# The second bias of each expert tile, as one product of a one-hot column with a table of parts

## The chip, the cores and the metric

One core of one Trainium2 chip runs the kernel. Its engines are named as in the profile: PE (TensorE, matmuls; PEld is its weight load), DVE (VectorE), ACT (ScalarE), POOL (GpSimd) and SP (SyncE, which only issues transfers). The metric is device time in microseconds (us), the median of the runs.

## The reference, cut to what matters

4096 rows of 128 values go through a graph layer (a dense product with a 4096 x 4096 matrix) and then through a layer of 64 experts, of which each row uses two:

```
x = x + gnn(layernorm(x), adj, kernel, bias, beta)
logits = z @ Wr + br                  # z = layernorm(x)
top2, gates = top_k(logits, 2), softmax of the two
for e in 64 experts:
    h = relu(z @ W1[e] + b1[e])       # 128 -> 256
    y = h @ W2[e] + b2[e]             # 256 -> 128
    out += gate[:, e] * y
x = x + out
```

The change is about `b2[e]`, the bias of the second product.

## The kernel before, in words

**The first part** (0 to about 242 us) streams the matrix through a ring and multiplies it on PE, in ten groups of row tiles: seven of four tiles, one of two, and two of one tile. For each group the rows are normalised, routed to experts, and scattered by POOL into a list of rows per expert in the chip's main memory (`dispatch`). Most chunks of the matrix are split into a high and a low part (`adj_high`, made by ACT, `adj_low`, made by DVE), so that PE can multiply them as float32r, which takes one product where float32 is written as two (the trace shows two MATMUL entries for one float32 product, and one for a float32r product).

**The expert part** (about 242 to 367 us) works on tiles of 128 rows, each of one expert. 92 tiles run here, the last two of them only because tiles are handled in fours. A tile `t` has slot `s = t % 8`; eight tiles are an octet, and octets from the second on run in a loop on each engine (`Fori`), with their index in a register. For one tile:

- SP (slots 0 to 3) or ACT (slots 4 to 7) issues two loads: the weights of the expert (`w_sb`, from `w_pack`) and the rows (`xin`). The loads of the next octet's slots 4 to 7 stand in ACT's queue behind the copies of this octet's slots 4 to 7. Once per octet each of the two reads the start rows of four tiles from a table into registers (`load_starts`); ACT does it between the last copy of one octet and the first of the next.
- PE turns the rows (`turn_x`, L1190, one entry), DVE copies them out (`copy_xt`, L966), PE multiplies with W1 (`up`, L1196, four entries), and DVE adds b1 and takes the maximum with 0 (`relu`, L976, two instructions; ahead of them L971 makes the rows' destinations `ans`).
- PE computes the answer (`down`): first b2 is put into the bank by a product of the bias column, broadcast over 128 columns, with the identity (L1207, two entries), then the two halves of W2 are added (L1210, four entries).
- ACT copies the answer to `y_sb` (`copy_y`, L707), and POOL scatters its 128 rows into `y_tok` by an indirect transfer (`scatter_answers`, L593).

The order on PE is, in each step, `turn_x` of tile t+3, `down` of t, `up` of t+2. Four banks hold answers (`DEEP`), so `down(t)` waits for `copy_y(t-4)`. Before a tile's `ans` is written again, DVE waits until the scatter of the tile eight before it has landed (`y_out[s]`).

The list of tiles is made in two goes. 16 early tiles (`EARLY`) are listed by DVE while the first part still runs (`list_early`); the rest is listed by DVE between its steps for the first octet (`list_counts`, `list_totals`, `list_experts`, `list_starts`, `list_to_tables`), with PE turning the lists around.

**The end** (367 us on): SP waits for the scatters, loads the answers back, ACT and DVE weight and add them, and SP stores the result.

Of the kernel before, what the change touches and what calls it, by code (L numbers as in the profile page):

```python
# [16 lines left out]
P = 128  # L17
N = 4096
D = 128
H = 256  # L20
E = 64
K = 2
EPS = 1e-5
HC = H // P
# [19 lines left out]
B1_COL = H + HC * D  # L44
B2_COL = B1_COL + HC
WCOLS = B2_COL + 1
QUAD = 4
SLOTS = 8
# [130 lines left out]

def program(nc, x, adj_t, gnn_w, gnn_b, beta, wr, br, w_pack, out):  # L180
    rows = nc.dram_tensor("dispatched_rows", [E * EXPERT_ROWS, ROW], F32).ap()
    y_tok = nc.dram_tensor("expert_answers", [N * K, D], F32).ap()
    with ExitStack() as ctx:
        def sb(name, shape, dt=F32):
            return ctx.enter_context(nc.sbuf_tensor(name, shape, dt))

        def sem(name):
            return ctx.enter_context(nc.semaphore(name))
# [37 lines left out]
        ones_f = sb("ones_f", [P, P])  # L226
        iota_e = sb("iota_e", [P, E])
        iota_back = sb("iota_back", [P, 1])
# [118 lines left out]
        early_list_turned = sem("early_list_turned")  # L347
        early_table_ready = sem("early_table_ready")
        total_done = sem("total_done")
        list_ready = sem("list_ready")  # L350
# [85 lines left out]
        def _(sp):  # L436
# [35 lines left out]
            for g in range(1, GROUPS):  # L472
                for k in range(chunks_of(g)):
                    load_chunk(g, k)
                    for _ in range(PADS[g - 1][k] if g <= len(PADS) else 0):
                        start = padded // PAD_BLOCKS % 2 * E
                        sp.dma_start(blocks[:, padded:padded + PAD_BLOCKS],
                                     pad_rows[start:start + E, None, :].to_broadcast([E, PAD_BLOCKS, PAD_RUN * ROW])).then_inc(prefilled, 16)
                        padded += PAD_BLOCKS
            assert padded == P // PAD_RUN  # L480

# [41 lines left out]
        def _(pool):  # L523
# [16 lines left out]
                               pattern=[[-1, P]], channel_multiplier=1)  # L540
            pool.iota(iota_e[:], [[1, E]], base=0, channel_multiplier=0, allow_small_or_imprecise_dtypes=True)
            pool.iota(iota_back[:], [[0, 1]], base=-P, channel_multiplier=1, allow_small_or_imprecise_dtypes=True)
            pool.iota(iota_part[:], [[0, 1]], base=0, channel_multiplier=1, allow_small_or_imprecise_dtypes=True)
            pool.iota(answer_tab[:], [[K, TILES], [1, K]], base=0, channel_multiplier=TILES * K,
# [67 lines left out]
        def _(act):  # L612
# [64 lines left out]
            for g in range(1, FULL + 1):  # L677
                copy_agg(g - 1)
                round_chunk(g, 3)
                root(g - 1)  # L680
                round_chunk(g, 4)
                normalise(g - 1)
                round_chunk(g, 5)
                copy_z1t(g - 1)
                round_chunk(g, 6)
                for k in range(PARTS):
                    if g < FULL:
                        round_chunk(g + 1, k)
            for g in range(FULL, GROUPS):
# [6 lines left out]
                copy_z1t(g)  # L696
            act.wait_ge(early_table_ready, 1)
            act.wait_ge(diff_ready, 1)
            nc.scalar.activation(ex[:], diff[:], ACT.Exp).then_inc(ex_ready, 1)

            act.sem_inc(y_ready, DEEP)

            def copy_y(turn, s):


                act.wait_ge(down_done, turn * SLOTS + (s + 1 + DEEP))
                nc.scalar.copy(y_sb[:, s, :], down_ps[down_bank(turn, s)][:, 0:D]).then_inc(y_ready, 1)  # L707

            starts = load_starts(ACTIVATION, early_table, SLOTS + SP_SLOTS, SLOTS - SP_SLOTS)
            for s in range(SLOTS):  # L710
                copy_y(0, s)
                if s >= SP_SLOTS:
                    load_tile(act, starts[s - SP_SLOTS], s)
            act.wait_ge(table_ready, 1)
            quads = quads_in_use(act)
            wait_all_scattered(act)
# [26 lines left out]
        def _(dve):  # L743
# [108 lines left out]
            def list_early():  # L852
# [13 lines left out]
                v.tensor_reduce(expert, past[:], AX_X, ALU.add)  # L866
                own.after(v.tensor_reduce(first, lw[:], AX_X, ALU.max))
                own.after(v.tensor_scalar(wanted, iota_part[:], first, float(P), ALU.subtract, ALU.mult))
                own.after(v.scalar_tensor_tensor(out=start_row, in0=expert, scalar=float(EXPERT_ROWS), in1=wanted,
# [4 lines left out]
            for g in range(1, FULL + 1):  # L874
                residual(g - 1)
                low_part(g, 3)
                shifts(g - 1)
                low_part(g, 4)
                low_part(g, 5)
                low_part(g, 6)  # L880
                add_diag(g)
                choose(g - 1)
                if g < FULL:
                    low_part(g + 1, 0)
                place(g - 1)
                if g < FULL:
                    low_part(g + 1, 1)
                    low_part(g + 1, 2)
# [36 lines left out]

            def list_experts():
                v.tensor_reduce(first, lw[:], AX_X, ALU.max)
                v.scalar_tensor_tensor(out=own_handled[:], in0=iota_e[:], scalar=expert, in1=handled[:], op0=ALU.is_equal, op1=ALU.mult)
                own.after(v.scalar_tensor_tensor(out=own_spare[:], in0=iota_e[:], scalar=expert, in1=spare[:], op0=ALU.is_equal, op1=ALU.mult))
                v.tensor_reduce(latest, own_spare[:], AX_X, ALU.add)  # L930
                own.after(v.tensor_reduce(held, own_handled[:], AX_X, ALU.add))
# [88 lines left out]
        def _(pe):  # L1020
# [179 lines left out]
            def down(turn, s):  # L1200
# [65 lines left out]
```

## Time and profile before

| | |
|---|---|
| median of 3 runs | 396.62 us (394.02 to 397.06) |
| the profiled execution | 392.57 us, of which 390.7 us are the span of the profile |
| PE busy | 340.7 us (87%), weight load 282.1 us |
| DVE busy | 301.3 us (77%) |
| POOL busy | 218.9 us (56%) |
| ACT busy | 165.5 us (42%) |

The busy time of an engine leaves out its register instructions, its waits and its issuing of transfers. The profiled execution is 4.05 us shorter than the median of the three runs.

### The profile page before, as it was taken

The numbers are of one execution on the slowest core, as the hardware profiler recorded it, in microseconds if no ns is written. First come the engines' busy times: TensorE is split into PE (matmuls) and PEld (weight loads), VectorE is DVE, ScalarE is ACT, GpSimd is POOL, SyncE is SP. The second block draws the span as 40 slices with busy tenths as digits, with TensorE's granted clock in tenths as the row PEclk, the third lists the DMA queues.
The fourth block names the chain that finished last, engine by engine and source line by source line (L and its number), as shares of the span: only waits on it lengthen the run. The fifth ranks groups of instructions, "written<-read, shape, count | busy, mean of one in ns | idle before, by whom it ended". The sixth has DMA issues, their size and how long they took to land.

```text
span 390.7 us, 8569 instructions
## 1 busy us (share of the span) xinstructions
PE 340.7 (87%) x2076; PEld 282.1 (72%) x2076; DVE 301.3 (77%) x924; ACT 165.5 (42%) x267; POOL 218.9 (56%) x219
## 2 busy tenths in 40 slices
PE   5899899897999999999998993899999999999300
PEld 1345685784886877868878982899999999999200
DVE  3779879879989899899895754986777776777177
ACT  2576575556673864756633213111222211222163
POOL 4360003038887857848575673547777777777500
PEclk9999999999999999999999997899999999999955
DMA  8999999998996997969968055589999999996197
GB/s 299 357 426 390 346 423 404 354 428 324 409 375 252 420 365 282 421 227 406 404 248 331 31 164 177 163 237 302 299 298 295 309 305 278 290 294 204 32 374 266
DMA packets 45561, 119.28 MB, mean 305 GB/s; under 512 B 7641, under 2 KB 19566, under 8 KB 37346
## 3 DMA queue, kind: packets, MB, share of 16 engines
q1 hardware_dynamic: 29090, 97.21, 66.7%
q10 hardware_dynamic: 11520, 13.26, 11.4%
q0 software_dynamic: 4928, 8.54, 6.0%
q8 instruction: 10, 0.16, 0.2%
q14 instruction: 13, 0.11, 0.1%
HBM read 104.02 MB, written 16.65 MB: 309 GB/s over the span
## 4 chain that ended last, share of the span: by engine, by line
PE 38%; DVE 29%; DMA 18%; ACT 8%; issue 4%; SPq 3%; DVEq 0%; POOLq 0%; POOL 0%; ACTq 0%
DVE adj_low L778 14%; DMA adj_ring<-adj_t 14%; PE bank L1196 9%; PE bank L1074 7%; PE bank_pair L1210 5%; PE bank L1210 4%; ACT adj_high L649 4%; ACT payload L664 3%; PE bank L1190 3%; PE bank_pair L1207 2%; PE bank L1207 2%; DVE x_sb L1012 2%; DMA expert_answers<-adj_ring,ans 2%; DVE adj_ring L814 1%; DVE x_sb L789 1%
## 5 line engine op out<-in xcount | busy, mean ns | idle before, releaser
L778 DVE TENSOR_TENSOR adj_low<-adj_ring,adj_high 128x2048 fp32r<-128x2048 f32 x47 | 107.0, 2286 | 16.0 <-ACT adj_high L649 15.9
L585 POOL DMA_INDIRECT dispatched_rows<-payload,slot x64 | 91.5, 1430 | 48.4 <-DMA dispatched_rows<-pad_rows 18.3
L649 ACT CAST adj_high<-adj_ring 128x2048 fp32r<-128x2048 f32 x47 | 89.5, 1906 | 53.5 <-DMA adj_ring<-adj_t 32.2
L593 POOL DMA_INDIRECT expert_answers<-adj_ring,ans x90 | 88.4, 983 | 34.5 <-ACT adj_ring L707 17.7
L1088 PE MATMUL bank<-adj_high,z_hi 128*128 128x512 f32 (+1 forms) x200 | 79.5, 401 | 1.0 <-ACT adj_high L649 1.0
L1089 PE MATMUL bank<-adj_high,z_lo 128*128 128x512 f32 (+1 forms) x200 | 74.8, 378 | 0.0
L1074 PE MATMUL bank<-adj_ring,z_sb 128*128 128x128 f32 (+2 forms) x240 | 63.5, 414 | 5.1 <-DVE z_sb L764 3.8
L976 DVE TENSOR_SCALAR adj_ring<-bank,adj_ring 128x128 f32<-128x128 f32 x184 | 56.0, 346 | 12.1 <-PE bank L1196 9.8
L1196 PE MATMUL bank<-xt_sb,adj_ring 128*128 128x128 f32 x368 | 57.2, 279 | 0.2 <-DVE xt_sb L966 0.2
L1074 PEld LDWEIGHTS bank<-adj_ring,z_sb 128*128 128x128 f32 x240 | 35.7, 191 | 25.9 <-issue 22.0
L1092 PE MATMUL bank<-adj_low,z_hi 128*128 128x512 f32 (+1 forms) x200 | 50.7, 378 | 0.2 <-DVE adj_low L778 0.2
L1196 PEld LDWEIGHTS bank<-xt_sb,adj_ring 128*128 128x128 f32 x368 | 49.4, 195 | 0.6 <-DVE xt_sb L966 0.6
L1088 PEld LDWEIGHTS bank<-adj_high,z_hi 128*128 128x128 f32 x200 | 37.7, 189 | 9.0 <-issue 1.7
L1089 PEld LDWEIGHTS bank<-adj_high,z_lo 128*128 128x128 f32 x200 | 37.7, 189 | 7.8 <-issue 1.7
L1092 PEld LDWEIGHTS bank<-adj_low,z_hi 128*128 128x128 f32 x200 | 36.0, 188 | 7.7 <-DVE adj_low L778 0.6
L571 POOL TENSOR_TENSOR more<-mask 128x128 bf16<-128x128 bf16 x7 | 12.5, 1789 | 49.4 <-DVE mask L831 49.3
L707 ACT COPY adj_ring<-bank_pair 128x128 f32<-128x128 f32 x47 | 11.6, 267 | 60.3 <-PE bank_pair L1210 56.2
L1210 PE MATMUL bank_pair<-adj_ring 128*128 128x128 f32 x188 | 29.8, 282 | 0.5 <-DVE adj_ring L976 0.4
L971 DVE TENSOR_TENSOR ans<-adj_ring,skip_tab 128x1 int32<-128x1 f32 x92 | 14.6, 158 | 18.3 <-DMA expert_answers<-adj_ring,ans 14.7
L1210 PE MATMUL bank<-adj_ring 128*128 128x128 f32 x180 | 27.9, 277 | 0.2 <-DVE adj_ring L976 0.2
L707 ACT COPY adj_ring<-bank 128x128 f32<-128x128 f32 x45 | 12.0, 266 | 37.1 <-PE bank L1210 34.0
L1190 PE MATMUL bank<-ident,adj_ring 128*128 128x128 f32 x92 | 25.9, 284 | 1.5 <-DVEq L960 0.9
(155 smaller groups left out, 419.9 us busy)
## 6 DMA issues: line engine op xcount, KB each, us to landing
adj_ring<-adj_t SPq DMA_DIRECT2D x64, 1024.0 KB, 9.0
adj_ring<-w_pack SPq DMA_DIRECT2D x52, 257.5 KB
adj_ring<-w_pack ACTq DMA_DIRECT2D x40, 257.5 KB
dispatched_rows<-pad_rows SPq DMA_DIRECT2D x8, 528.0 KB, 11.6
adj_ring<-expert_answers SPq DMA_DIRECT2D x8, 512.0 KB, 6.5
adj_ring<-dispatched_rows SPq DMA_DIRECT2D x52, 66.0 KB
adj_ring<-dispatched_rows ACTq DMA_DIRECT2D x40, 66.0 KB
out<-x_sb SPq DMA_DIRECT2D x8, 256.0 KB, 4.1
```

The lines of the kernel that those rows point to most:

```text
L585: pool.indirect_dma_start(rows, bass.IndirectOffsetOnAxis(ap=slot[:, b, t, k:k + 1], axis=0), payload[:, b, t, k, :], None).then_inc(scatt ...
L593: pool.indirect_dma_start(y_tok, bass.IndirectOffsetOnAxis(ap=ans[:, s:s + 1], axis=0), y_sb[:, s, :], None, bounds_check=N * K - 1, oob_i ...
L649: nc.scalar.copy(high[:, m % PARTS], adj_sb[:, slot_of(g, k)]).then_inc(hi_ready, 1)
L778: v.tensor_tensor(low[:, m % PARTS], adj_sb[:, slot_of(g, k)], high[:, m % PARTS].bitcast(F32), ALU.subtract).then_inc(lo_ready, 1)
L976: last = v.tensor_scalar(h_sb[:, s % DEEP, c, :], up_ps[s % 2][:, c * P:(c + 1) * P], w_sb[:, s, B1_COL + c:B1_COL + c + 1], 0.0, ALU.add, ...
L1074: last = mm(agg_ps[g % 2][:, 0:TILES_OF[g] * P], z_sb[:, j, :], chunk[:, u, :], start=(k + u == 0), stop=(k + 1 == chunks_of(g) and u + 1 ...
L1088: mm(agg, z_hi[:, first + u, :], high_part[:, u, :], start=(k + u == 0), stop=False)
L1089: mm(agg, z_lo[:, first + u, :], high_part[:, u, :], start=False, stop=False)
L1092: last = mm(agg, z_hi[:, first + u, :], low_part[:, u, :], start=False, stop=False)
L1190: nc.tensor.transpose(xt_ps[s % 2][:, 0:P], xin[:, s, 0:D], ident[:]).then_inc(x_turned, 1)
L1196: last = mm(up_ps[s % 2][:, c * P:(c + 1) * P], w_sb[:, s, c * P:(c + 1) * P], xt_sb[:, s % 2, :], start=True, stop=True)
L1210: last = mm(y, h_sb[:, s % DEEP, c, :], w_sb[:, s, H + c * D:H + (c + 1) * D], start=False, stop=(c == HC - 1))
```

## The change

The bias no longer travels with an expert's weights (`w_pack` has 514 columns where it had 515). Instead a table `b2_parts` of 128 rows is made once: rows 0 to 63 hold the 64 biases rounded to float32r, rows 64 to 127 what the rounding left. For each tile a column `of_tile` has a 1 in row e and in row 64+e. One float32r product of that column, broadcast over 128 columns, with the table gives the bias for all 128 rows of the tile. The columns come from `chosen`, in which column t belongs to tile t; ACT copies column t to `of_tile` two tiles ahead of its copy of the answers (`AHEAD`), as float32r, and PE waits for it.

```
-                mm(y, w_sb[:, s, B2_COL:B2_COL + 1].to_broadcast([P, P]), ident[:], start=True, stop=False)
+                pe.wait_ge(chosen_copied, turn * SLOTS + (s + 1))
+                mm(y, of_tile[:, s:s + 1].to_broadcast([P, P]), b2_parts[:], start=True, stop=False)
...
+            for s in range(AHEAD):
+                nc.scalar.copy(of_tile[:, s:s + 1], chosen[:, s:s + 1]).then_inc(chosen_copied, 1)
+            def copy_chosen(tile, s):
+                nc.scalar.copy(of_tile[:, s:s + 1], chosen[:, bass.ds(tile, 1)]).then_inc(chosen_copied, 1)
             def copy_y(turn, s):
+                copy_chosen(turn * SLOTS + (s + AHEAD), (s + AHEAD) % SLOTS)
                 act.wait_ge(down_done, turn * SLOTS + (s + 1 + DEEP))
                 nc.scalar.copy(y_sb[:, s, :], down_ps[down_bank(turn, s)][:, 0:D]).then_inc(y_ready, 1)
...
             act.wait_ge(table_ready, 1)
+            act.wait_ge(rest_chosen_ready, 1)
...
+                if g == 2:                                   # SP: load the 64 biases twice
+                    for half in range(2):
+                        sp.dma_start(b2_in[half * E:(half + 1) * E, :], b2).then_inc(b2_landed, 16)
...
+                if g == 3:                                   # ACT
+                    act.wait_ge(b2_landed, 2 * 16)
+                    nc.scalar.copy(b2_parts[:], b2_in[:]).then_inc(b2_high_ready, 1)
...
+                if g == 4:                                   # DVE
+                    dve.wait_ge(b2_high_ready, 1)
+                    v.tensor_tensor(b2_parts[E:P, :], b2_in[E:P, :], b2_parts[E:P, :].bitcast(F32), ALU.subtract).then_inc(b2_ready, 1)
...
+                v.tensor_scalar(own_expert[:], iota_twice[:], expert, None, ALU.is_equal)   # DVE, list_early
+                dve.wait_ge(early_chosen_turned, 1)                                         # DVE, list_experts
+                v.tensor_scalar(own_expert[:], iota_twice[:], expert, None, ALU.is_equal)
...
+            pe.wait_ge(early_table_ready, 1)                 # PE, after the last router
+            nc.tensor.transpose(early_ps[:, E + P:E + 2 * P], own_expert[:], ident[:]).then_inc(early_chosen_turned, 1)
             ranks(GROUPS - 1)
+            pe.wait_ge(b2_ready, 1)
+            pe.wait_ge(chosen_ready, 1)
...
+            act.wait_ge(early_chosen_turned, 1)              # ACT, before the exponentials
+            nc.scalar.copy(chosen[:, 0:EARLY], early_ps[:, E + P:E + P + EARLY]).then_inc(chosen_ready, 1)
...
                     nc.tensor.transpose(last_ps[0:3, 0:P], lst[:], ident[:])
+                    nc.tensor.transpose(last_ps[:, 2 * P:3 * P], own_expert[:], ident[:])   # PE, s == 4
...
                 v.tensor_copy(table[:], last_ps[0:3, 0:P]).then_inc(table_ready, 1)
+                v.tensor_copy(chosen[:, EARLY:EARLY + P], last_ps[:, 2 * P:3 * P]).then_inc(rest_chosen_ready, 1)
```

POOL's `iota_e` becomes the first half of `iota_twice` (128 values where there were 64), and POOL clears the last two columns of `chosen`.

## Rows read from the trace of the kernel before

**Rows 1.** Busy time by stretch: each engine, then clock, DMA share, GB/s.

```profile
0.00:220.00 220.00, 204.83 (x932) 151.14 (x933) 183.59 (x416) 125.70 (x129) 114.69 (x110) 1.00 0.88 351
...
242.00:262.00 20.00, 18.53 (x132) 16.87 (x133) 16.33 (x84) 4.08 (x12) 9.84 (x10) 0.88 0.63 178
...
302.00:322.00 20.00, 20.00 (x178) 19.74 (x177) 14.90 (x65) 4.16 (x18) 15.12 (x17) 1.00 0.98 311
```

**Rows 2.** One line's instructions: the scatter L593, 262 to 366 us.

```profile
L593 POOL DMA_INDIRECT expert_answers<-adj_ring,ans x81: 981/982/991, 262.6 to 365.7; - x81
...
  issue: 14.9, 49
...
  DVE ans L971: 14.7, 34
```

**Rows 3.** Timeline of POOL, and the end of the chain of waits.

```profile
262.56 0.98 POOL L593 DMA_INDIRECT expert_answers<-adj_ring,ans  x1 [2.56 <-ACT adj_ring L707]
...
367.04 0.98 POOL L593 DMA_INDIRECT expert_answers<-adj_ring,ans  x1 [0.31 <-issue]
...
367.04 2.21 DMA expert_answers<-adj_ring,ans
```

**Rows 4.** Timeline of PE over one tile: start, us, line, count.

```profile
305.08 0.27 PE L1190 MATMUL bank<-ident,adj_ring 128*128 128x128 f32 x1
305.19 0.39 PE L1207 MATMUL bank_pair<-ident,adj_ring 128*128 128x128 f32 x2
305.42 0.61 PE L1210 MATMUL bank_pair<-adj_ring 128*128 128x128 f32 x4
305.86 0.61 PE L1196 MATMUL bank<-xt_sb,adj_ring 128*128 128x128 f32 x4
306.31 0.27 PE L1190 MATMUL bank<-ident,adj_ring 128*128 128x128 f32 x1
```

**Rows 5.** PE with other widths (timelines), and weight loads of float32r and bfloat16.

```profile
222.57 0.61 PE L1049 MATMUL bank<-wr_sb,z1t 128*128 128x64 f32 x4
...
223.02 0.44 PE L1074 MATMUL bank<-adj_ring,z_sb 128*128 128x128 f32 x2
...
199.95 0.28 PE L1088 MATMUL bank<-adj_high,z_hi 128*128 128x256 f32 x1
200.07 0.28 PE L1089 MATMUL bank<-adj_high,z_lo 128*128 128x256 f32 x1
...
L1092 PEld LDWEIGHTS bank<-adj_low,z_hi 128*128 128x128 f32 x200 | 36.0, 188 | 7.7 <-DVE adj_low L778 0.6
...
226.99 0.10 PEld L1059 LDWEIGHTS bank<-seen,ones_b 128*128 128x128 bf16 x1
```

**Rows 6.** Timeline of one octet on ACT, with one weight load of PE.

```profile
281.37 0.30 PEld L1207 LDWEIGHTS bank<-ident,adj_ring 128*128 128x128 f32 x2
...
281.86 0.43 ACT L707 COPY adj_ring<-bank_pair 128x128 f32<-128x128 f32 x2 [2.92 <-PE bank_pair L1210]
282.35 0.27 ACT L707 COPY adj_ring<-bank 128x128 f32<-128x128 f32 x1
...
284.80 0.27 ACT L707 COPY adj_ring<-bank_pair 128x128 f32<-128x128 f32 x1 [0.96 <-PE bank_pair L1210]
...
286.03 0.27 ACT L707 COPY adj_ring<-bank_pair 128x128 f32<-128x128 f32 x1 [0.96 <-issue]
...
286.71 0.34 ACTq L390 DMA_DIRECT2D adj_ring<-dispatched_rows  x1
...
288.48 0.27 ACT L707 COPY adj_ring<-bank 128x128 f32<-128x128 f32 x1 [0.96 <-PE bank L1210]
...
291.66 0.43 ACT L707 COPY adj_ring<-bank_pair 128x128 f32<-128x128 f32 x2 [2.92 <-PE bank_pair L1210]
```

**Rows 7.** Groups by line and form: the nearest prices for the added small instructions.

```profile
L692 ACT CAST early_table<-bank 1x16 int32<-1x16 f32 x1 | 0.2, 162 | 2.7 <-PE bank L1120 2.7
...
L944 DVE TENSOR_SCALAR again_diag<-ident,again 128x128 f32<-128x128 f32 x1 | 0.3, 287 | 0.0
```

More of the change, by code:

```diff
@@ L44 @@
 B1_COL = H + HC * D
-B2_COL = B1_COL + HC
-WCOLS = B2_COL + 1
+WCOLS = B1_COL + HC
+AHEAD = 2
 QUAD = 4
@@ L177, in after, with program @@
         self.eng.wait_ge(self.sem, self.n)
-def program(nc, x, adj_t, gnn_w, gnn_b, beta, wr, br, w_pack, out):
+def program(nc, x, adj_t, gnn_w, gnn_b, beta, wr, br, w_pack, b2, out):
     rows = nc.dram_tensor("dispatched_rows", [E * EXPERT_ROWS, ROW], F32).ap()
@@ L226, in program @@
         ones_f = sb("ones_f", [P, P])
-        iota_e = sb("iota_e", [P, E])
+        iota_twice = sb("iota_twice", [P, 2, E])
+        iota_e = iota_twice[:, 0, :]
+        b2_in = sb("b2_in", [P, D])
+        b2_parts = sb("b2_parts", [P, D], F32R)
+        own_expert = sb("own_expert", [P, 2, E])
+        chosen = sb("chosen", [P, EARLY + P + AHEAD])
+        of_tile = sb("of_tile", [P, SLOTS], F32R)
         iota_back = sb("iota_back", [P, 1])
@@ L348, in program @@
         early_table_ready = sem("early_table_ready")
+        b2_landed = sem("b2_landed")
+        b2_high_ready = sem("b2_high_ready")
+        b2_ready = sem("b2_ready")
+        early_chosen_turned = sem("early_chosen_turned")
+        chosen_turned = sem("chosen_turned")
+        chosen_ready = sem("chosen_ready")
+        chosen_copied = sem("chosen_copied")
+        rest_chosen_ready = sem("rest_chosen_ready")
         total_done = sem("total_done")
@@ L540, in _ @@
                                pattern=[[-1, P]], channel_multiplier=1)
-            pool.iota(iota_e[:], [[1, E]], base=0, channel_multiplier=0, allow_small_or_imprecise_dtypes=True)
+            pool.iota(iota_twice[:], [[0, 2], [1, E]], base=0, channel_multiplier=0, allow_small_or_imprecise_dtypes=True)
             pool.iota(iota_back[:], [[0, 1]], base=-P, channel_multiplier=1, allow_small_or_imprecise_dtypes=True)
+            pool.memset(chosen[:, EARLY + P:], 0.0)
             pool.iota(iota_part[:], [[0, 1]], base=0, channel_multiplier=1, allow_small_or_imprecise_dtypes=True)
@@ L701, in _ @@
             act.sem_inc(y_ready, DEEP)
+            act.wait_ge(chosen_ready, 1)
+            for s in range(AHEAD):
+                nc.scalar.copy(of_tile[:, s:s + 1], chosen[:, s:s + 1]).then_inc(chosen_copied, 1)
+            def copy_chosen(tile, s):
+                nc.scalar.copy(of_tile[:, s:s + 1], chosen[:, bass.ds(tile, 1)]).then_inc(chosen_copied, 1)
             def copy_y(turn, s):
+                copy_chosen(turn * SLOTS + (s + AHEAD), (s + AHEAD) % SLOTS)
                 act.wait_ge(down_done, turn * SLOTS + (s + 1 + DEEP))
@@ L926, in list_experts @@
             def list_experts():
+                dve.wait_ge(early_chosen_turned, 1)
+                v.tensor_scalar(own_expert[:], iota_twice[:], expert, None, ALU.is_equal)
                 v.tensor_reduce(first, lw[:], AX_X, ALU.max)
-                v.scalar_tensor_tensor(out=own_handled[:], in0=iota_e[:], scalar=expert, in1=handled[:], op0=ALU.is_equal, op1=ALU.mult)
-                own.after(v.scalar_tensor_tensor(out=own_spare[:], in0=iota_e[:], scalar=expert, in1=spare[:], op0=ALU.is_equal, op1=ALU.mult))
+                v.scalar_tensor_tensor(out=own_handled[:], in0=iota_e, scalar=expert, in1=handled[:], op0=ALU.is_equal, op1=ALU.mult)
+                own.after(v.scalar_tensor_tensor(out=own_spare[:], in0=iota_e, scalar=expert, in1=spare[:], op0=ALU.is_equal, op1=ALU.mult))
                 v.tensor_reduce(latest, own_spare[:], AX_X, ALU.add)
@@ L1252 @@
     b1 = a(L0_ffn_b1).reshape(E, HC, P).transpose(0, 2, 1)
-    b2 = a(L0_ffn_b2).reshape(E, P, 1)
     arrays = {
@@ L1256 @@
         "beta": a(L0_gnn_beta).reshape(P, TILES), "wr": a(L0_ffn_Wr), "br": a(L0_ffn_br),
-        "w_pack": np.concatenate([w1, w2, b1, b2], axis=2),
+        "w_pack": np.concatenate([w1, w2, b1], axis=2), "b2": a(L0_ffn_b2),
     }
```

## The prediction

> **What bounds the kernel now.** I read the busy time by stretch first, to see what kind of stage the change touches. The first 220 us are a mixture of PE, DVE and DMA [rows 1]; the change adds only single small instructions there. The per-tile edit lies in the expert part. There PE looks like the bound: in 302 to 322 us it is busy for all of 20.00 us, while POOL is at 15.12 of 20 us and the DMA share is 0.98 [rows 1].
>
> The second view, the instructions of one line, says otherwise. The 81 scatters of L593 between 262 and 366 us start at 262.6 (first) and 365.7 (last), which is 103.1 us for 80 steps, or 1.289 us each [rows 2]. Each is busy 0.982 us, and what is left, 0.30 us, is "issue": POOL waiting for nothing [rows 2]. So POOL's 76% is a full engine, one scatter after another. The timeline gives the two ends: POOL waits 2.56 us for ACT ahead of the scatter of tile 8 at 262.56, and the last one starts at 367.04 [rows 3]. Those are 81 steps, 104.48 us, 1.290 each: from tile 8 on POOL hardly waits. The chain then goes from the landing of that last scatter to the loads of the answers. The chain of waits prints mostly PE lines for this part, but PE's row for one tile is shorter: 305.08 to 306.31 for eleven entries, 1.23 us, 0.1118 each [rows 4]. PE is ahead, and it is the scatters that hold it back: DVE waited 14.7 us, 34 times, for a landed scatter before it could write `ans` [rows 2].
>
> So the end of the expert part is: start of the scatter of tile 8, plus 81 times 1.29, unless some other engine becomes slower than 1.29 us per tile, or 10.31 us per octet (8 x 1.289).
>
> **The change, part by part.**
>
> *The product.* Two entries of 0.1118 us go, one float32r entry with 128 columns comes. No row shows that form. From below: 64-column float32 entries also start 0.1125 us apart (222.57 to 223.02 for four), although they have half of the columns, and 256-column float32r entries start 0.12 us apart [rows 5]. So an entry has a floor of about 0.11 us from its weight load, whatever its width up to there. From above: the two float32 entries, 0.224 us, if a narrow float32r product runs through the array as slowly as a float32 one. I take 0.112, since the float32r rows with twice the columns are already at it. PE's tile is then 1.118 us (0.112 saved, 92 tiles: 10.3 us of PE time), or 1.23 at the upper bound. None of it is on the path while POOL needs 1.289.
>
> The weight load of float32r takes 188 ns in the rows, that of bfloat16 0.10 us [rows 5]. The Trainium skill (TensorE: Matmul & The Clock Gate, Weight-path perf modes) says that the fast weight load is on for 128 weights of any type but FP32, which would let the float32r load be short as well. By that rule the product could cost about 0.06 us and PE's tile 1.07. The float32r rows here speak against it, and with POOL as the bound it would not move the sum.
>
> *The copy of a column on ACT, and the new wait on PE.* This is the part that can cost. ACT gains one 128 x 1 copy per tile; the nearest row is the 1 x 16 copy with 162 ns [rows 7], and up to 0.27 (the 128 x 128 copy, rows 6) from above. I take 0.16 to 0.20, and another 0.1 us of its queue for the register address, an estimate from the 0.3 us in which POOL's queue handles its own wait, move and issue [rows 2]. What matters is where these stand. ACT's octet [rows 6] reads: first copy at 281.86; it has been late (the second follows at once, two copies in 0.43 us); then at PE's pace; from 284.80 on each copy is followed by two loads to issue, so that a tile takes ACT at least from 286.03 to 287.05 plus the dispatch of the next copy, about 1.13 us; and between the last copy (288.48) and the next octet's first (291.66) it needs 3.18 us, for two loads, the loop and the reading of the start rows. 281.86 to 291.66 is 9.80 us, exactly eight PE tiles of 1.225, and less than POOL's 10.31.
>
> In the changed kernel the column of slot 2 is copied by the step of slot 0, which is behind the reading of the start rows. PE's `down` of slot 2 now waits for that; before, it was slot 4 that first needed a copy of the new octet (four banks). So a loop closes over ACT and PE. From the point T where ACT is through with the start rows: column copy, signal and start of the product, 0.30; the product and the four W2 entries up to ACT's copy, 0.98 before (281.37 to 282.35, rows 6) less 0.11, 0.87; two more tiles of PE, 2.24: ACT copies slot 4 at T+3.41. Then three tiles at ACT's own pace, 1.13 plus the new column copy. Its address (0.1) and its share of the engine (0.07 to 0.16, the pace at which the two late copies follow each other) make that 1.30, or 3.90: slot 7 at T+7.31. Plus 3.18: 10.49 us per octet, against POOL's 10.31. The bounds: 1.20 us per tile and hence 10.19, or 1.36 and 10.67. I take 10.49, so POOL waits 0.18 us per octet. The reading of start rows stands in the octets from tile 8 to tile 72, eight periods; after that POOL runs on at its own pace. Eight times 0.18 is 1.4 us; bounds 0 and 2.9.
>
> PE's added wait instruction itself is hidden in its queue. Behind the waiting `down` stand `up` of t+2 and `turn_x` of t+4, and for these DVE waits; DVE is busy 14.90 of 20 us [rows 1] and catches up.
>
> *Before the loop.* The two own_expert instructions and the copy out of the bank are 128 x 128 on DVE, 287 ns as L944 [rows 7], about 0.26 each at the pace of a full queue. The one in `list_early` and PE's early turn lie where those engines wait for others: nothing. The early `chosen` copy on ACT is ahead of the wait for the last group: nothing. Without that cover each would be 0.3. The one in `list_experts` lies in the DVE queue ahead of the list that PE waits for, in a stretch with 16.33 of 20 us DVE busy [rows 1]: 0.26. Against it, PE saves about 0.2 on tile 0, where part of the stretch runs at the half clock (mean granted 0.88 of 2.4 GHz, so some of it at 1.2). The copy to `chosen` is mostly hidden, 0 to 0.26, take 0.1. Ahead of tile 8 ACT has its column copy behind the start rows, 0.30. Tile 8's scatter starts 0.26 - 0.2 + 0.1 + 0.30 = 0.46 us later; bounds 0 and 0.9. PE's further turn is paid for by the shorter products around it.
>
> *In the first part.* A 128 x 128 copy on ACT (0.27), a subtraction on DVE (0.2), two 32 KB loads. DVE and ACT take turns on the path there; 0.2, bounds 0 and 0.6. POOL's longer iota and the memset: 0.1 at a point where everybody waits for the first chunks. Four bytes less per row of weights: nothing.
>
> *Sum.* 0.2 + 0.46 + 1.4 = 2.1 us. On the profiled execution's 392.57 that is 394.7, on the median of 396.62 it is 398.7, 0.5% more. The profiled execution lies 1% under the median, and about 1%, 4 us, is also what a measurement of this kernel can tell from no change.
>
> **The rivals.**
>
> *Rival A, ACT's loop stays under POOL's 10.31.* For it: the lower bound 10.19. Only 0.66 us is added: 397.3.
>
> *Rival B, slower: the loop over ACT's start rows and the column two tiles ahead is the bound by more than noise.* Everything turns on its period. It costs from 10.31 on, and with 0.66 us spent elsewhere it passes 1% (3.97 us) at 10.31 + 3.31/8 = 10.72. It gets there if the narrow float32r product takes 0.224: the first product 0.11 longer, two tiles 0.22 longer, 10.82 per octet, 4.1 + 0.66 = 4.8 us, 401.4. It gets nearly there if the column copy with its register address costs ACT 0.23 (upper bound, 10.67). With both, 11.0 and 6.2 us, 402.8. For it: no row shows either form. Against it: the float32r rows at 256 columns. That the product saves nothing, so that the change does not do what it says, is the same case.
>
> *Rival C, faster: PE is the bound.* Then 92 x 0.112 = 10.3 us go: 386.3. For it: PE has no idle time in the loop. Against it: POOL's even 1.289 with 0.30 of issue, and DVE's waits for landed scatters. The Trainium skill (Perfetto Trace Analysis, Identifying the Most-Contended Engine) says to take the engine with the highest occupancy, for PE its weight-load share, and to optimise it first. By that rule it is PE (19.74 of 20 us against POOL's 15.12), and the result would be this rival. I give it little, for a queue that never waits is full at 76% too.
>
> **How the numbers follow.** The forecast (398.7, from 397.9 to 400.2) has 0.42, rival A 0.22, rival B 0.27, rival C 0.05, and 0.04 is for what I have not seen, half to each side. Slower by over 1% is B and a share of the unseen, 0.28; faster by over 1% is C and its share, 0.06; within 1% is the rest, 0.66. The range reaches from below A, with the spread of the runs, to the single-cause end of B: 395 to 402.8.
>
> **What would show it.** Right: scatters 1.289 apart within an octet, a gap of POOL of some tenths at the first tile of each octet, named ACT; one float32r entry for the bias of some 0.11 us of pace; PE idle ahead of that product in the third tile of each octet, released by ACT's column copy; ACT's octets some 10.5 us long. Wrong in A's direction: no such gap. In B's: the bias entry followed by the next after 0.2 us or more, octets of 10.7 us and above. In C's: scatters closer than 1.289. A change in the first part of over 1 us would also make the forecast wrong.

## The result, and the profile after

The change makes the kernel slower by 0.7%: 397.69 us (393.81 to 400.15, 12 runs) against 394.57 us (393.34 to 397.06, 12 runs), ratio 1.0073, 95% interval 1.0046 to 1.0101. A second series of the same kernel gave 398.39 us against 394.84, 1.0061 (1.0027 to 1.0096). The ratios leave out executions more than 1.5% longer than the fastest of their kernel, here the longest of the twelve. The profile recorded with the change is of that longest execution (400.15 us, span 398.3), so the rows below are, where nothing else is said, from a second profile of the changed kernel, with a span of 395.0 us.

First the busy time by stretch, with the columns of [rows 1] (this line from the recorded profile):

```profile
302.00:322.00 20.00, 18.01 (x155) 17.43 (x155) 13.78 (x62) 5.25 (x31) 14.56 (x15) 1.00 0.97 295
```

PE was busy for all of 20 us [rows 1] and now has 2 us free, ACT has gone from 4.16 to 5.25, and POOL, at 14.56, is no busier. Second, the line of the new product and that of the column copies:

```profile
L1248 PE MATMUL bank_pair<-b_parts,of_tile x41: 296/306/307, 261.8 to 365.4; 128*128 128x128 f32 x41
L1248 PEld LDWEIGHTS bank_pair<-b_parts,of_tile x40: 185/190/190, 262.9 to 365.3; 128*128 128x128 f32 x40
...
  ACT of_tile L730: 7.8, 8
```

```profile
L730 ACTq FUSED_REGOPS  x81: 37/43/65, 264.0 to 365.7; - x81
L730 ACT CAST of_tile<-chosen x81: 191/193/203, 264.1 to 365.8; 128x1 fp32r x81
```

One entry per tile stands where two stood [rows 4]; its weight load is 190 ns; PE waits eight times for ACT's column, 7.8 us together, once per octet. A column copy is 193 ns busy. Third, PE around that wait, and one octet of ACT, to be read beside [rows 4, 6]:

```profile
305.40 0.27 PE L1230 MATMUL bank<-ident,adj_ring 128*128 128x128 f32 x1
306.65 0.29 PE L1248 MATMUL bank<-b_parts,of_tile 128*128 128x128 f32 x1 [0.98 <-ACT of_tile L730]
...
307.73 0.27 PE L1230 MATMUL bank<-ident,adj_ring 128*128 128x128 f32 x1
...
308.85 0.27 PE L1230 MATMUL bank<-ident,adj_ring 128*128 128x128 f32 x1
```

```profile
296.01 0.19 ACT L730 CAST of_tile<-chosen 128x1 fp32r x1 [2.90 <-issue]
296.11 0.26 ACT L735 COPY adj_ring<-bank_pair 128x128 f32<-128x128 f32 x1
...
297.18 0.27 ACT L735 COPY adj_ring<-bank 128x128 f32<-128x128 f32 x1 [0.46 <-PE bank L1251]
...
299.41 0.27 ACT L735 COPY adj_ring<-bank_pair 128x128 f32<-128x128 f32 x1 [0.76 <-PE bank_pair L1251]
...
303.15 0.26 ACT L735 COPY adj_ring<-bank 128x128 f32<-128x128 f32 x1
...
306.32 0.19 ACT L730 CAST of_tile<-chosen 128x1 fp32r x1 [2.91 <-issue]
```

A tile that does not wait takes PE 1.12 us (307.73 to 308.85; 1.23 before). The octet of ACT reads from column copy to column copy: 1.17 us to the copy of slot 2's answer, 2.23 to slot 4's, 3.74 to slot 7's, 3.17 to the next octet's first column: 10.31 us. Fourth, POOL, where two pauses stand out in what is from tile 8 on else an even 1.28 to 1.36:

```profile
274.37 0.98 POOL L611 DMA_INDIRECT expert_answers<-adj_ring,ans  x1 [0.30 <-issue]
276.54 0.98 POOL L611 DMA_INDIRECT expert_answers<-adj_ring,ans  x1 [1.19 <-ACT adj_ring L735]
...
317.83 0.98 POOL L611 DMA_INDIRECT expert_answers<-adj_ring,ans  x1 [0.31 <-issue]
319.92 0.99 POOL L611 DMA_INDIRECT expert_answers<-adj_ring,ans  x1 [1.11 <-ACT adj_ring L735]
```

They are the scatters of tile 16 (2.17 us after its forerunner) and of tile 49 (2.09). And last, the chain of waits of the recorded profile, 284 to 289 us, whose like before ran through PE:

```profile
284.69 0.34 ACTq L401
285.19 0.34 ACTq L404
...
286.31 0.32 ACTq L389
...
288.00 0.30 PE bank L1248
288.30 0.50 PE bank L1251 x4
288.79 0.45 PE bank L1236 x4
```

The chain now goes eight times, once per octet from tile 16 on, through ACT's queue (the issues of loads L401 and L404, the reading of the start rows L389) into the bias product.

### The profile page after: what moved, and what is told of

Same layout as the page of the kernel before. It is cut to its first block, busy times and chain, and to the rows that moved or that the text cites. A ratio compares the mean times of both kernels' runs of the same rounds, so it can differ in the third digit from the quotient of the medians.

```text
span 398.3 us, 8667 instructions
## 1 busy us (share of the span) xinstructions
PE 336.3 (84%) x1986; PEld 275.0 (69%) x1986; DVE 301.1 (76%) x928; ACT 175.2 (44%) x363; POOL 219.5 (55%) x220
## 3 DMA queue, kind: packets, MB, share of 16 engines
q10 hardware_dynamic: 11520, 13.24, 11.1%
## 4 chain that ended last, share of the span: by engine, by line
DVE 35%; PE 27%; ACTq 10%; DMA 9%; ACT 9%; issue 8%; SPq 2%; POOLq 0%; POOL 0%; DVEq 0%
DVE adj_low L807 17%; PE bank L1110 9%; DMA adj_ring<-adj_t 6%; PE bank L1236 5%; ACT adj_high L667 4%; ACTq L404 4%; PE bank L1251 3%; ACTq L401 3%; ACT payload L682 3%; PE bank_pair L1251 3%; ACTq L389 2%; DVE x_sb L1048 2%; DMA x_sb<-x 2%; DVE x_sb L818 2%; DVE adj_ring L843 1%
## 5 line engine op out<-in xcount | busy, mean ns | idle before, releaser
L603 POOL DMA_INDIRECT dispatched_rows<-payload,slot x64 | 89.6, 1399 | 48.3 <-DMA dispatched_rows<-pad_rows 17.7
L1110 PE MATMUL bank<-adj_ring,z_sb 128*128 128x128 f32 (+2 forms) x240 | 65.3, 424 | 4.4 <-DVE z_sb L793 4.4
L1110 PEld LDWEIGHTS bank<-adj_ring,z_sb 128*128 128x128 f32 x240 | 36.8, 195 | 25.9 <-issue 24.5
L1128 PE MATMUL bank<-adj_low,z_hi 128*128 128x512 f32 (+1 forms) x200 | 51.5, 382 | 0.7 <-DVE adj_low L807 0.7
L730 ACT CAST of_tile<-chosen 128x1 fp32r (+1 forms) x92 | 17.8, 194 | 58.0 <-issue 58.0
L1251 PE MATMUL bank_pair<-adj_ring 128*128 128x128 f32 x188 | 32.2, 294 | 1.5 <-DVE adj_ring L1012 1.4
L1251 PE MATMUL bank<-adj_ring 128*128 128x128 f32 x180 | 29.8, 288 | 0.1
L1251 PEld LDWEIGHTS bank_pair<-adj_ring 128*128 128x128 f32 x188 | 25.1, 194 | 2.2 <-DVE adj_ring L1012 2.2
L1002 DVE COPY xt_sb<-bank 128x128 f32<-128x128 f32 x92 | 25.6, 279 | 0.8 <-PE bank L1230 0.8
```

Source lines behind the costliest of these rows:

```text
L603: pool.indirect_dma_start(rows, bass.IndirectOffsetOnAxis(ap=slot[:, b, t, k:k + 1], axis=0), payload[:, b, t, k, :], None).then_inc(scatt ...
L1110: last = mm(agg_ps[g % 2][:, 0:TILES_OF[g] * P], z_sb[:, j, :], chunk[:, u, :], start=(k + u == 0), stop=(k + 1 == chunks_of(g) and u + 1 ...
L1128: last = mm(agg, z_hi[:, first + u, :], low_part[:, u, :], start=False, stop=False)
L1251: last = mm(y, h_sb[:, s % DEEP, c, :], w_sb[:, s, H + c * D:H + (c + 1) * D], start=False, stop=(c == HC - 1))
```

## The experiments

All times are medians beside runs of the kernel before on the same chip. From the traces I took four numbers of each kernel: the start of the first turn of rows (the end of the first part), the time from there to the scatter of tile 8, the time from that to the last scatter ("the loop"), and the median period of ACT's octets from tile 16 to 80. Each of the four is read from one execution. Where POOL holds the others back, single periods scatter (9.6 to 11.0 us with columns four ahead) and their mean is near POOL's pace, so there the median says no more than that ACT is not the bound.

| kernel | time, before (us) | ratio (95%) | expert part starts | to tile 8 | loop | ACT period |
|---|---|---|---|---|---|---|
| before | 394.57 | 1 | 242.03 | 20.52 | 104.48 | 10.02 |
| before, again | 394.57, 394.74 | 1.0000 (0.9972 to 1.0028) | 244.77 | 20.15 | 104.87 | 9.91 |
| the change | 397.69, 394.57 | 1.0073 (1.0046 to 1.0101) | 246.38 | 20.13 | 107.02 | 10.33 |
| the change, again | 398.39, 394.84 | 1.0061 (1.0027 to 1.0096) | 244.89 | 20.47 | 106.05 | 10.30 |
| columns 4 ahead | 395.91, 394.84 | 1.0028 (1.0000 to 1.0055) | 244.50 | 20.72 | 105.25 | 9.84 |
| preparation only | 395.75, 394.84 | 1.0016 (0.9989 to 1.0043) | 245.16 | 20.83 | 105.07 | 9.91 |
| fixed columns | 396.81, 394.84 | 1.0055 (1.0029 to 1.0081) | 245.91 | 20.39 | 105.19 | 9.88 |
| late biases | 395.83, 394.74 | 1.0037 (1.0012 to 1.0061) | 242.24 | 20.39 | 105.90 | 10.32 |
| columns 1 ahead | 409.47, 394.74 | 1.0367 (1.0318 to 1.0415) | 244.44 | 20.27 | 117.85 | 11.43 |
| 4 ahead, late biases | 394.72, 394.74 | 1.0010 (0.9977 to 1.0042) | 243.82 | 20.58 | 104.88 | 10.09 |
| before, lighter scatter | 393.33, 394.41 | 0.9972 (0.9943 to 1.0001) | 242.13 | 20.03 | 101.67 | 9.80 |
| change, lighter scatter | 397.10, 394.41 | 1.0067 (1.0034 to 1.0101) | 244.64 | 20.13 | 104.84 | 10.30 |
| 4 ahead, late, lighter | 392.00, 394.41 | 0.9942 (0.9907 to 0.9977) | 243.93 | 20.28 | 101.36 | 9.54 |
| early loads, late table | 396.88, 394.41 | 1.0056 (1.0032 to 1.0080) | 243.42 | 20.17 | 107.97 | 10.31 |

**The change once more, no edit.**

> The changed kernel once more, for a second profile. The recorded profile of the change is the longest of its twelve executions, and 4.45 us of its 7.6 us lie before the expert part. If these belong to the change, this profile shows them too (first turn of rows at 246 us); if they are scatter between executions, it starts the expert part at 242 to 244 us. Both readings: the eight periods of ACT from tile 8 on are 10.3 us long, and the scatter of the first tile of an octet comes with a gap of 1.29 to 1.35 us or more. Time against the kernel before: +2 to +4 us.

The expert part starts at 244.89, between the two readings. The gaps and periods are as expected; the time is 2.4 us over before by the ratio. Some 1.5 us of the recorded profile's length are scatter between executions of the first part. The pause ahead of tile 16 (2.17) and the one ahead of tile 49 (2.09) were not in the expectation.

**Columns four tiles ahead.**

```
-AHEAD = 2
+AHEAD = 4
```

> Columns copied four tiles ahead instead of two: PE no longer waits for a column at slot 2 of each octet, all else is the same, ACT has as much to do. If the loop over ACT's start rows costs the time, the periods of ACT fall to about 10.0 us until POOL holds them back, PE has no wait for of_tile, and the time is 1 to 2.5 us under the change. If the cost is ACT's added work or the preparation, the time stays within 0.5 us of the change.

```profile
DVE ans L1007 <- DMA expert_answers<-adj_ring,ans: 20.0, 37, 1.5
POOL expert_answers L611 <- issue: 18.3, 60, 0.3
```

These are lines of its totals of waits. The wait of PE for of_tile is gone from them, ACT's period is 9.84, and what DVE now waits for is POOL's landed scatters, 20.0 us (14.7 in [rows 2], 7.8 in the changed kernel). The loop is 105.25, and the ratio 1.0028 against 1.0073 and 1.0061: 1.5 us less, in the expected range. The intervals of the ratios overlap, so the times alone would not settle it; the loops (105.25 against 107.02 and 106.05) point the same way. With as many column copies, made earlier, the loop is only 0.6 us over the mean of the two of before.

**Preparation only.**

```
-                copy_chosen(turn * SLOTS + (s + AHEAD), (s + AHEAD) % SLOTS)
...
-                pe.wait_ge(chosen_copied, turn * SLOTS + (s + 1))
-                mm(y, of_tile[:, s:s + 1].to_broadcast([P, P]), b2_parts[:], start=True, stop=False)
+                mm(y, w_sb[:, s, B2_COL:B2_COL + 1].to_broadcast([P, P]), ident[:], start=True, stop=False)
```

> All preparation of the change (table of parts, columns, the further turns and copies), but each tile's bias is still the product with the identity, and no column is copied in the loop. If the preparation costs what the change costs, +2 to +3 us over the kernel before; by my sum it is +0.2 in the first part and up to +0.4 at tile 8, so +0.2 to +1.

0.6 us by the ratio, interval -0.4 to 1.7: my sum holds. What the whole change costs is more than the preparation by the first series of the change (from 1.0046); the interval of the second (from 1.0027) overlaps.

**Fixed columns.**

```
-            for s in range(AHEAD):
+            for s in range(SLOTS):
                 nc.scalar.copy(of_tile[:, s:s + 1], chosen[:, s:s + 1]).then_inc(chosen_copied, 1)
...
-                copy_chosen(turn * SLOTS + (s + AHEAD), (s + AHEAD) % SLOTS)
...
-                pe.wait_ge(chosen_copied, turn * SLOTS + (s + 1))
+                if isinstance(turn, int) and turn == 0 and s == 0:
+                    pe.wait_ge(chosen_copied, SLOTS)
```

> The new product, but with eight columns copied once before the loop and used for all tiles (the bias of the first eight tiles' experts stands for every tile's). PE saves its 0.11 us per tile and ACT gets nothing to do. If PE bounded the expert part, -8 to -10 us against the kernel before; if POOL does, within 1 us of the kernel before plus the preparation, with scatters 1.289 us apart throughout.

The columns of the first eight tiles stand for those of all 92, so this kernel leaves out the right bias of the rest. PE's saving is here in full, and neither ACT nor PE has anything added in the loop. Nothing is gained: the loop takes 105.19 us. That settles rival C. The time is 2.2 us above before, more than the "plus the preparation" that I expected (0.6), by intervals that just overlap (1.0029 to 1.0081 and 0.9989 to 1.0043). I have no cause for the median. The profile shows none in the loop, but one in the first part of the execution it was taken of: between the products of the third and fourth group lie 27.20 us, where all thirteen other profiles have 25.55 to 25.59. PE had stood idle for 2.66 us there, and its granted clock then was the lower of its two levels (0.50, which is 1.2 GHz), with products 0.43 us apart instead of 0.23 (columns as in [rows 1], the clock third from the end):

```profile
98.80:102.20 3.40, 3.36 (x12) 3.12 (x13) 2.96 (x6) 0.00 (x0) 2.83 (x4) 0.50 1.01 425
```

**The kernel before once more, no edit.**

> The kernel before once more, for a second profile to set the others against. If the 2.6 to 4.5 us by which all kernels with the preparation begin the expert part later belong to the preparation, this profile begins it at 242 us again, has 27.8 us between the products of the second and the third group (all others had 29.1 to 29.6), and a gap of under 1.6 us ahead of the scatter of tile 16 (the others 1.84 to 3.0). If they are scatter between executions, these numbers lie among the others'. Time ratio 1.00.

This took something away from me. The expert part starts at 244.77, as late as in the changed kernels, and the interval between the second and third group is 29.54 us, though it has no added loads. Only the gap ahead of tile 16 came as expected, 1.69. So neither a start at 244 nor a 29 us interval is a mark of the change. The clock differs as well: in the first profile of this kernel (242.03) and in that of late biases (242.24) PE has the full clock from 4 to 239 us, in this one it is at 0.50 from 9.6 to 13.0, from 43.7 to 47.1 and, inside that interval, from 94.9 to 98.3 us. It is not the whole of the scatter: 4 ahead, late, lighter has 29.21 us with neither the early loads nor a lower clock there.

**Late biases.** Loads behind the last matrix load, the table made ahead of the last group's `copy_agg` and `residual`.

```
-                if g == 2:
+                if g == GROUPS - 1:
                     for half in range(2):
                         sp.dma_start(b2_in[half * E:(half + 1) * E, :], b2).then_inc(b2_landed, 16)
```

> The change, but the two loads of the biases stand at the end of SP's matrix loads instead of amid them, and the table is made by ACT and DVE ahead of the last group. In all profiles with the preparation these two loads held SP's queue for 1.7 to 3 us at 75 us, where the transfers are full, and the interval between the second and the third group's products was 1.4 us longer than before. If that is their doing, the interval falls back to 27.8 us and the time is 1 to 2 us under the change; if not, it stays at 29 and the time is that of the change.

1.0037 against 1.0067 (mean of the two series): 1.2 us less, by intervals that overlap; interval between the groups 27.64. After the run before it, that interval proves little. One thing in the first part is sharp, though. From the fourth group on (some 125 us) the products of the groups of four tiles are 25.85 to 25.89 us apart, but between the fifth and sixth group's products it took 26.42 or 26.43 in every profile that makes the table early, and 25.87 to 25.89 in every other. The changed kernel shows why:

```profile
145.41 0.43 DVE L860 TENSOR_TENSOR mask<-hot 128x256 bf16<-128x256 f32 x1
145.87 0.29 DVE L915 TENSOR_TENSOR b_parts<-b_in,b_parts 64x128 fp32r<-64x128 f32 x1
146.19 2.40 DVE L807 TENSOR_TENSOR adj_low<-adj_ring,adj_high 128x2048 fp32r<-128x2048 f32 x1
```

and the kernel before, second profile:

```profile
145.94 0.43 DVE L831 TENSOR_TENSOR mask<-hot 128x256 bf16<-128x256 f32 x1
146.29 2.28 DVE L778 TENSOR_TENSOR adj_low<-adj_ring,adj_high 128x2048 fp32r<-128x2048 f32 x1
```

From the mask to the next chunk are 0.78 us against 0.35, and that chunk takes 2.40 against 2.28: together the 0.55 us. The chain of waits of both kernels lies on DVE from 143 to 176 us but for some 4 us on ACT. In that stretch this DVE instruction is paid for in full, and more.

**Columns one tile ahead.**

```
-AHEAD = 2
+AHEAD = 1
```

> Columns copied one tile ahead: the loop over ACT closes one PE tile earlier, at slot 1. With the loop as the cause, ACT's periods grow from 10.3 by one PE tile of 1.11 to about 11.4 us, the scatter of every octet's first tile has a gap of about 2.4 us, and the time is 7 to 9 us over the change. If the wait for the column is not what sets the period, the time is that of the change.

```profile
299.07 0.19 ACT L730 CAST of_tile<-chosen 128x1 fp32r x1 [2.90 <-issue]
299.17 0.26 ACT L735 COPY adj_ring<-bank_pair 128x128 f32<-128x128 f32 x1
...
300.85 0.27 ACT L735 COPY adj_ring<-bank_pair 128x128 f32<-128x128 f32 x1 [1.33 <-PE bank_pair L1251]
...
302.92 0.27 ACT L735 COPY adj_ring<-bank 128x128 f32<-128x128 f32 x1 [1.71 <-PE bank L1251]
```

The period is 11.43, as worked out, and the first scatter of most octets comes with a gap of 2.3 to 3.0. The loop is 117.85 us, 11.1 longer than the mean of the four loops with two columns ahead (106.74). Eight times 1.12 are nine of them. Two octets took 13.0 and 13.1 us, 1.6 more than the others; the rows show one, with slots 1 and 2 waiting 1.33 and 1.71 for PE. In both, PE had stood idle for 1.6 us for ACT's column, and its granted clock then was 0.50:

```profile
295.90:299.30 3.40, 1.79 (x13) 1.30 (x12) 1.91 (x9) 0.51 (x4) 2.33 (x3) 1.00 0.92 283
299.30:302.70 3.40, 3.30 (x15) 3.33 (x16) 0.87 (x4) 0.57 (x4) 1.72 (x2) 0.50 0.57 158
...
347.10:350.50 3.40, 3.40 (x18) 3.40 (x17) 0.87 (x4) 0.71 (x4) 1.96 (x2) 0.50 0.54 158
```

The four entries of L1251 took 1.16 us there (299.65) where they take 0.66 at the full clock (303.33). The time is 11.9 us over the change by the ratios, more than the 7 to 9 expected; the lower clock is a part of that which the expectation did not have.

**Four ahead and late biases.** Both edits.

> Both together: columns four tiles ahead and the late loads of the biases. If the two causes add, the time is that of the kernel before within 0.5 us, and not below it, since POOL's 1.289 us per tile stay. Below it by over 1 us would mean that PE's saved product is worth something after all.

0.4 us over before, interval -0.9 to 1.7. As expected the cost is gone, within the noise, and there is no gain; the interval of late biases alone (1.0012 to 1.0061) overlaps.

**Three kernels with a lighter scatter.** The kernel before, the change, and the one with both remedies each scatter 64 rows of a tile instead of 128 and read rows of x back at the end in place of the answers.

```
-                pool.indirect_dma_start(y_tok, bass.IndirectOffsetOnAxis(ap=ans[:, s:s + 1], axis=0),
-                                        y_sb[:, s, :], None, bounds_check=N * K - 1,
+                pool.indirect_dma_start(y_tok, bass.IndirectOffsetOnAxis(ap=ans[0:P // 2, s:s + 1], axis=0),
+                                        y_sb[0:P // 2, s, :], None, bounds_check=N * K - 1,
...
-                sp.dma_start(y_in[:, c * OUT_CH:(c + 1) * OUT_CH], answers[:, c * OUT_CH:(c + 1) * OUT_CH]).then_inc(y_back[c], 16)
+                for k in range(K):
+                    sp.dma_start(y_in[:, c * OUT_CH:(c + 1) * OUT_CH, k], x_tiles[:, c * OUT_CH:(c + 1) * OUT_CH]).then_inc(y_back[c], 16)
```

> The kernel before with a scatter of 64 of each tile's 128 rows, and rows of x in place of the answers read back at the end, so that POOL has less than PE to do per tile. If POOL was the bound, PE's 1.226 us per tile become it: ACT's periods 9.8 us, first copy of tile 8 to that of tile 88 in 98 us, and the time 4 to 6 us under the kernel before. If PE was the bound all along, nothing changes.

> The change with the same lighter scatter. If the loop over ACT sets 10.3 us per octet whatever POOL does, its periods stay at 10.3 and it gains nothing against the change, so that it is 5 to 7 us slower than the kernel before with the lighter scatter. If ACT's 10.3 us were only POOL's pace handed back, they fall to 9 to 9.8 us and this is no slower than that one.

> Columns four tiles ahead, late loads of the biases, and the lighter scatter: neither POOL nor the loop over ACT in the way. If PE's saved product is worth its 0.11 us per tile once nothing else binds, the periods fall to 8.9 us and the time is 6 to 8 us under the kernel before with the lighter scatter. If the transfers, busy for 0.95 to 1.0 already, are the next bound, the periods stay at 9.4 to 9.8 us and it gains 0 to 3 us.

The scatter's line, kernel before and change:

```profile
L594 POOL DMA_INDIRECT expert_answers<-adj_ring,ans x82: 902/907/917, 262.2 to 363.8; - x82
...
  ACT adj_ring L708: 19.7, 46
```

```profile
L612 POOL DMA_INDIRECT expert_answers<-adj_ring,ans x80: 902/907/911, 261.4 to 366.0; - x80
```

Half of the rows make a scatter only 8% shorter: 0.907 us where it was 0.982, 1.212 with its issue, 9.70 per octet. The pace fell by 0.077 us with the 0.075 of the instruction, so instruction and issue set it. That is a small step, yet it orders the three. The kernel before goes to 9.80, PE's eight tiles of 1.226, and POOL now waits for ACT's copies 46 times: the loop is 2.8 to 3.2 us shorter, and the time 1.1 less, since the end grew by 2 us with its twice as many loads. The first of the three gained less than the 4 to 6 us expected also because its loop has gaps of 2.30, 1.66 and 2.75 us ahead of tiles 16, 24 and 64. The change stays at 10.30 per octet and is 3.8 us slower than the kernel before with the same scatter (by the ratios), so 10.30 is ACT's own loop and not POOL's pace handed back. Here the gap at the first tile of the octet stands out, 1.81 to 1.85 us from tile 24 to tile 56 against 1.21:

```profile
305.10 0.91 POOL L612 DMA_INDIRECT expert_answers<-adj_ring,ans  x1 [0.30 <-issue]
306.92 0.91 POOL L612 DMA_INDIRECT expert_answers<-adj_ring,ans  x1 [0.91 <-ACT adj_ring L736]
308.13 0.91 POOL L612 DMA_INDIRECT expert_answers<-adj_ring,ans  x1 [0.30 <-issue]
```

The kernel with both remedies has a loop of 101.36, with scatters 1.20 to 1.22 us apart but for three gaps (2.28, 1.57 and 3.02 us ahead of tiles 16, 48 and 64), and is 1.2 us faster than the kernel before with the lighter scatter, by intervals that overlap. So no run here shows PE's saving worth anything beyond noise; within its octets POOL stopped it again, and not the transfers that I had named as the next bound.

**Early loads, late table.**

> The two loads of the biases amid the matrix loads as in the change, but the table made ahead of the last group. It separates the loads from the instructions. All six profiles with the table made in the first part had 26.42 us between the products of the fifth and sixth group, and all four others 25.88: if DVE's subtraction is the cause, this one has 25.88. If the loads cost besides, the interval between the second and third group is 29.2 and the time is nearer to the change than to the kernel with both late.

25.88 between the fifth and sixth group: the 0.54 us are DVE's subtraction. ACT's copy moved with it, but that lay at 113.4 us, in an interval of 25.56 us with it and 25.55 without. The other interval is 28.45, and the time is 1.0056, nearer to the change than to the kernel with both late (1.0037), but with intervals that overlap. Its own profile had the longest loop of those with two columns ahead, 107.97, with gaps of 2.85 and 2.54 us ahead of tiles 16 and 24. Behind the second is a late landing:

```profile
265.62 6.02 DMA adj_ring<-dispatched_rows
271.64 0.12 issue
271.76 0.42 PE bank L1230
```

PE had waited twice, 0.97 and 0.85 us, and worked at the lower clock from 271.9 to 275.3:

```profile
271.90:275.30 3.40, 3.40 (x16) 3.27 (x16) 1.28 (x6) 0.45 (x3) 1.38 (x2) 0.50 0.84 257
```

ACT's copy of tile 17 waited 0.85 us for PE there, its octet took 11.56 us, and so the next one began late. Ahead of tile 16, ACT did not wait for PE; one issue in its queue was slow, as in the recorded profile of the change (the second block):

```profile
266.65 1.40 ACTq L404 DMA_DIRECT2D adj_ring<-dispatched_rows  x1
```

```profile
269.61 1.54 ACTq L404
...
272.02 0.35 ACTq L404
```

## Why the prediction was right

The forecast was +2.1 us; the two series gave +2.9 and +2.4, both inside 1%. It was right in what bounds the kernel and in the loop that the change closes. That the sum came out is largely luck: the loop matched POOL instead of passing it, and most of what the expert part lost lay elsewhere.

*POOL bounds the expert part.* Right. With PE's product shortened and nothing else added (fixed columns) the loop took 105.19 us, against 104.48 and 104.87. Rival C is out. The rule of the Trainium skill (Perfetto Trace Analysis, Identifying the Most-Contended Engine), to optimise the engine with the highest occupancy first, would have led to it; the trace of this kernel disagrees, since an engine with 76% busy share and an issue of 0.30 us behind each instruction was the bound.

*The product, 0.112 us.* Right: PE's tile is 1.11 to 1.12 us, 1.118 predicted. Neither the upper bound of 0.224 nor the short weight load came about. The fast weight load that the Trainium skill describes (TensorE: Matmul & The Clock Gate, Weight-path perf modes) does not show in the trace for float32r: its weight load took 190 ns, as that of float32.

*The loop over ACT.* The mechanism is as described, and the trace has its four legs: 1.17 (1.17 predicted), 2.23 (2.24), 3.74 (3.90), 3.17 (3.18), together 10.31 instead of 10.49. The leg that was too long is that of the three tiles at ACT's pace, 1.23, 1.23 and 1.28 each instead of 1.30. With 10.31 the loop is no slower than POOL, so the "eight times 0.18" is wrong as a term: in the two profiles of the change the first scatters of the octets from tile 24 on came with gaps of 1.28 to 1.36, under 0.1 us each, and the "some tenths" named as a sign are not there. They appear only where POOL is lighter (1.81 to 1.85 against 1.21), and there the loop costs what it should, 3.8 us.

*What it cost all the same.* The loop took 107.02, 106.05, 105.90 and 107.97 us in the four profiles with two columns ahead and the full scatter, mean 106.74, 2.1 over the mean of the two of before (predicted 1.4). The four with the preparation but without that loop (four ahead, preparation only, fixed columns, four ahead with late biases) took 104.88 to 105.25, mean 105.10. So 1.6 us go with two columns ahead. Where they lie:

- Ahead of tile 49 all four have 2.1 us instead of 1.29, and no other kernel with the full scatter has that gap except the one with one column ahead. That is 0.8 us. What stops POOL's queue there I don't know; the answer had been ready for 2.7 us in the second profile, so it is not ACT's loop that POOL waits for. All three lighter kernels, the one before included, have a like pause ahead of tile 64 (2.75, 3.31, 3.02).
- Ahead of tile 16 they have 3.00, 2.17, 1.85 and 2.85, mean 2.47. The other four have 1.73 to 2.28, mean 1.97, and the kernel before 1.48 and 1.69. The columns are not shown to be the cause. The gap follows slow issues of load L404 in ACT's queue in the octet before: 1.54, 0.55 and 0.50, 0.65, and 1.40 us, and in the others 1.06 (four ahead) and 0.69 (fixed columns), where 0.34 is usual. Less what these took over 0.34, the gap is 1.55 to 1.85 in all eight. Why single issues are slow, and why that octet is late even without one, stays open.
- The gap of 2.54 ahead of tile 24 in one of the four came with a late landing and the lower clock; it is 0.3 us of the mean.

That a loop of 10.31 beside a bound of 10.31 cannot make good such delays, as the kernel before could with octets of 9.8 us, fits these numbers, but no run here separates it from the pause at tile 49.

*To the scatter of tile 8, +0.46.* Wrong: 20.13 to 20.47 against 20.15 and 20.52, so nothing. That PE's shorter products, which I took only for tile 0, paid for DVE's two instructions and ACT's column is my reading; no run separates them.

*In the first part, 0.2.* Too small. The subtraction alone costs 0.54, in a stretch where DVE is the chain. The rest is open: the eight kernels with the loads amid the matrix started the expert part at 243.4 to 246.4 us, mean 244.9, the six others at 242.0 to 244.8, mean 243.2. A change of over 1 us in the first part was named as a sign of a wrong forecast; the means differ by 1.8, but the two groups overlap. Take 0.54 from that difference and 1.2 us remain, which might be the loads, the stretches at the lower clock or other scatter. In the second profile of the change the two loads held SP's queue for 3.00 us, 75.23 to 78.23, but in the kernel before two loads of the matrix held it for 4.77 us at 72.53.

*Rival B* did not come about, but one tile less of distance makes it: 1.0367.

## What to carry to other kernels

An engine whose instructions follow each other at an even distance, with nothing that it waits for, can be full at a busy share of 76%; look for that before shortening the engine with the highest share. When a step is added to a queue that also reads registers or issues transfers once per round, ask how many tiles ahead of its user it runs, and add up the loop that closes: two columns ahead cost 0.7%, one cost 3.7%, four cost 0.3% or less, for an edit of one digit. A loop that just matches the bound hides its price: the same 10.30 us per octet cost 3.8 us once the scatter was lighter. And when one octet or group is longer than its like, look at the granted clock of that stretch before looking for a cause in the program.

## What was unexpected of the hardware

An indirect scatter of 64 rows took POOL 0.907 us, one of 128 rows 0.982. A float32r product with 128 columns cost PE one entry's pace of 0.11 us, and its weight load took 190 ns. The pause of POOL's queue ahead of tile 49, 2.09 or 2.10 us in the four profiles with two columns ahead and the full scatter, came at that tile in each of them, while the answer to be scattered had been ready for 2.7 us (second profile of the change). A single issue of a 66 KB load held ACT's queue for 1.54 us where the others held it for 0.34. After PE had stood idle for 1.6 us, its granted clock was at 0.50 from 299.3 to 302.7 us, and four entries took 1.16 us where they take 0.66.
